# Wide attention's output product: one 512-column matmul for y high times both halves of the weights

### Which function is being tuned?

```python
q = (hidden_states @ Wq).reshape(B, Sq, H, D)
k = (encoder_hidden_states @ Wk).reshape(B, Skv, H, D)
v = (encoder_hidden_states @ Wv).reshape(B, Skv, H, D)
q = rmsnorm(q, gq)
k = rmsnorm(k, gk)
scores = jnp.einsum('bqhd,bkhd->bhqk', q, k) * scale
attn = jax.nn.softmax(scores, axis=-1)
out = jnp.einsum('bhqk,bkhd->bqhd', attn, v)
out = out.reshape(B, Sq, H * D)
return out @ Wo
...
x = x + _L1_xattn_ref(_layernorm(x, axis=-1), ctx_1024, ...)
```

### What does the change do?

For each head, y high is multiplied by the high and the low weights in one matmul of 512 columns (256 of each part, from two places of the weight tensor), which fills both halves of the bank. y low times the high weights stays a matmul of 256 columns into the left half. At the end of a tile VectorE adds the right half to the residual and then the left half, in place, the second addition waiting for the first by a semaphore.

```diff
--- before.py
+++ after.py
@@ -1236,6 +1236,10 @@
         first = self.split + h * DIM
         return self.tensor[:, part, first:first + DIM]
 
+    def product_pair(self, h):
+        first = self.split + h * DIM
+        return self.tensor[:, :, first:first + DIM]
+
     def value(self, h):
         first = self.split + h * DIM
         return self.places[:, 0, first:first + P]
@@ -1340,6 +1344,8 @@
             "s_made", "max_made", "shift_made", "exp_made", "sum_made", "rsum_made", "pn_made"))
         pt_made, pt_out, y_made, y_hi, y_lo, o_made, res_made = (sem(n) for n in (
             "pt_made", "pt_out", "y_made", "y_hi", "y_lo", "o_made", "res_made"))
+
+        low_added = sem("low_added")
 
         def tile_of(u):
 
@@ -1449,9 +1455,9 @@
                     if q == 0:
                         wait(pe, res_made, t)
                     for h in range(QUAD):
-                        for a, b in ((0, 0), (1, 0), (0, 1)):
-                            mm = pe.matmul(o_ps[:, 0:DIM], y[:, a, h, :], w.product(b, q * QUAD + h),
-                                           start=(q + h + a + b == 0), stop=(q == NQ - 1 and h == QUAD - 1 and b == 1))
+                        pe.matmul(o_ps[:], y[:, 0, h, :], w.product_pair(q * QUAD + h), start=(q + h == 0), stop=False)
+                        mm = pe.matmul(o_ps[:, 0:DIM], y[:, 1, h, :], w.product(0, q * QUAD + h), start=False,
+                                       stop=(q == NQ - 1 and h == QUAD - 1))
                     mm.then_inc(o_made, 1)
 
                 def turn_x(u):
@@ -1593,6 +1599,8 @@
                         return
                     dve.wait_ge(o_made, u.n + 1)
                     dve.wait_ge(xres_in[s], 16 * (u.j + 1))
+                    dve.tensor_tensor(xres[:, s, :], o_ps[:, DIM:2 * DIM], xres[:, s, :], ALU.add).then_inc(low_added, 1)
+                    dve.wait_ge(low_added, t + 1)
                     dve.tensor_tensor(xres[:, s, :], o_ps[:, 0:DIM], xres[:, s, :], ALU.add).then_inc(res_made, 1)
 
                 dve.wait_ge(gains_in, 32)
```

### What did one profiled run look like?

How to read it: one execution, slowest core, us unless ns; L and a number is a source line. 1 busy time by engine, 2 the same in 40 slices (tenths; PEclk the granted TensorE clock), 3 DMA queues, 4 the chain that set the end, 5 groups by cost and what they waited for, 6 DMA issues and landing times. The chain is left out here.

```text
span 1045.2 us, 20402 instructions
## 1 busy us (share of the span) xinstructions
PE 925.4 (89%) x5964; PEld 788.8 (75%) x5964; DVE 764.0 (73%) x1681; ACT 514.5 (49%) x1088; POOL 515.2 (49%) x751
## 2 busy tenths in 40 slices
PE   2899898549999999993899999999999999957997
PEld 2667676437777877772798898888888889955886
DVE  5778888337567686762788888888888888834885
ACT  3477766313434344341455555555555555523664
POOL 4779888214436365443444444444444444304664
PEclk9899999658989999997999999999999999987999
DMA  4411101063010010102000000000000000001221
GB/s 150 155 36 38 53 26 31 19 241 138 1 39 23 21 40 0 41 1 58 2 18 24 23 23 23 23 23 23 23 23 23 23 23 15 11 11 41 76 74 52
DMA packets 41650, 43.99 MB, mean 42 GB/s; under 512 B 4712, under 2 KB 39020, under 8 KB 40832
## 3 DMA queue, kind: packets, MB, share of 16 engines
q1 hardware_dynamic: 41600, 43.39, 12.7%
HBM read 34.99 MB, written 8.39 MB: 41 GB/s over the span
## 5 line engine op out<-in xcount | busy, mean ns | idle before, releaser
L1619 POOL TENSOR_TENSOR w_rnorm<-w_ssq,minus_half 128x4 f32<-128x4 f32 x128 | 127.1, 1009 | 21.7 <-DVE w_ssq L1536 19.8
L1612 POOL TENSOR_TENSOR w_pn<-w_probs,w_rsums 128x256 f32<-128x256 f32 x64 | 39.3, 615 | 179.2 <-DVE w_rsums L1544 179.2
L1404 PE MATMUL w_q_ps<-w_weights,w_xnt 128*128 128x512 f32 x384 | 106.6, 413 | 5.6 <-DVE w_qn L1552 4.6
L1453 PE MATMUL w_o_ps<-w_weights,e_weights 128*128 128x256 f32 x768 | 106.7, 288 | 1.4 <-DVE e_weights L1560 1.4
L1499 ACT CAST e_weights<-w_y_ps 128x512 fp32r<-128x512 f32 x64 | 37.6, 588 | 123.1 <-PE w_y_ps L1442 123.1
L1453 PEld LDWEIGHTS w_o_ps<-w_weights,e_weights 128*128 128x128 f32 x768 | 95.1, 189 | 1.6 <-DVE e_weights L1560 1.6
L1536 DVE TENSOR_REDUCE w_ssq<-w_squares 128x4 f32<-128x516 f32 x128 | 83.8, 685 | 11.7 <-ACT w_squares L1481 9.5
L1155 POOL TENSOR_TENSOR e_gated<-e_gated,e_spread 128x512 f32<-128x512 f32 x44 | 56.9, 1293 | 71.5 <-ACT e_spread L953 71.4
L1404 PEld LDWEIGHTS w_q_ps<-w_weights,w_xnt 128*128 128x128 f32 x384 | 68.3, 191 | 18.9 <-DVE w_qn L1552 5.7
L884 PE MATMUL e_o_ps<-e_weights,e_acts 128*128 128x256 f32 x528 | 76.1, 294 | 3.1 <-DVE e_acts L1022 3.0
L884 PEld LDWEIGHTS e_o_ps<-e_weights,e_acts 128*128 128x128 f32 x528 | 67.7, 194 | 12.2 <-issue 8.1
(11 more groups left out here) (210 smaller groups left out, 2308.4 us busy)
## 6 DMA issues: line engine op xcount, KB each, us to landing
e_weights_raw<-in_e_w_dram SPq DMA_DIRECT2D x1, 2816.0 KB, 10.4
n_xt<-in_x_dram SPq DMA_DIRECT2D x16, 128.0 KB, 2.2
n_xres<-in_x_dram SPq DMA_DIRECT2D x16, 128.0 KB, 2.1
x_scratch<-n_xres SPq DMA_DIRECT2D x16, 128.0 KB, 1.7
e_xn<-x_scratch SPq DMA_DIRECT2D x4, 512.0 KB, 3.8
w_weights_raw<-in_w_wo_dram SPq DMA_DIRECT2D x1, 2048.0 KB, 11.2
e_xres<-x_scratch SPq DMA_DIRECT2D x4, 512.0 KB, 3.9
w_weights_raw<-in_w_wq_dram SPq DMA_DIRECT2D x1, 2048.0 KB, 9.4
```

Source lines behind the costliest of these rows:

```text
L1404: mm = pe.matmul(q_ps[:], xnt[:, a, k, :], wq[:, b, k, cols], start=(a + b + k == 0), stop=(b == 1 and k == DK - 1))
L1453: mm = pe.matmul(o_ps[:, 0:DIM], y[:, a, h, :], w.product(b, q * QUAD + h), start=(q + h + a + b == 0), stop=(q == NQ - 1 and h == QUAD - ...
L1612: pool.tensor_tensor(pn[:, u.m % 2], probs[:], rsums[:, :, None].to_broadcast([P, QUAD, SEQ]), ALU.mult).then_inc(pn_made, 1)
L1619: pool.tensor_tensor(rnorm[:, i, :], ssq[:, i, :], minus_half[:].to_broadcast([P, QUAD]), ALU.pow).then_inc(rnorm_made, 1)
```

### How long did it take before?

| | before |
|---|---|
| time, median of 3 runs | 1043.59 us (1039.09 to 1045.55) |
| span of the profiled execution | 1045.2 us |
| wide attention's matmuls into o_ps, first to last start | 517.6 to 932.4 us |
| 700 to 800 us: TensorE matmul busy, granted clock | 98.42 us, 1.00 |
| 700 to 800 us: VectorE busy | 86.10 us |
| 700 to 800 us: ScalarE busy | 54.00 us |
| 700 to 800 us: GpSimd busy | 44.55 us |

### What was predicted before the run?

VectorE with its loop over GpSimd was taken to set most of the wide attention's tile period; 0.33 us for each of 16 tiles, 5.3 us, minus TensorE's 1.3 us made +4.0 us: 1047.5 us, range 1040 to 1054 us.

### What happened to the run time?

Run time went up by 0.64%.

The changed kernel takes 1047.81 us (median of 4 runs, 1047.5 to 1050.01); the kernel before, run beside it, takes 1041.85 us (4 runs, 1039.09 to 1045.55). The ratio is 1.0064, with a 95% interval of 1.0037 to 1.0091: slower by about 6 us, under one per cent but outside the noise.

A forecast was written before the change was run, and what follows sets the result against it.

The forecast's parts named there:

- VectorE sets most of the tile's period: Wide attention: VectorE with its loop over GpSimd sets most of a tile's period, and TensorE fills the rest.
- A head costs TensorE 5 ns less, 1.3 us in all: Wide attention's products on TensorE: a head falls from 417 to 412 ns, 1.3 us for 256 heads.
- The second addition costs 0.425 us and about 0.10 us for the semaphore: Tile's end on VectorE: a second add of 425 ns plus a semaphore wait of 0.10 us, 0.53 us a tile.
- VectorE has 0.2 us of slack a tile, the wait for ScalarE's squares: Wide attention: VectorE's wait for squares, 2.2 us in 11 tiles, taken as slack of 0.2 us a tile.
- The other side, TensorE being the bound and the addition hidden, at 1038.5 us: Wide attention: one matmul fewer saves TensorE at most about 20 ns a head, 5 us, with the add in slack.

### Why was the prediction right in its time, and wrong in several of its terms?

The main cause, outright: in the wide attention VectorE's own time for a tile, with its loop through GpSimd, sets the period, and the change gives it one more instruction of 0.46 us per tile. With the addition left out two tiles took 53.42 us, exactly as before the change; with the additions kept and the wide matmul taken apart again they took 54.22 us, near the changed kernel's 54.25 us; and with the addition replaced by an equally long instruction elsewhere on VectorE 54.19 us. From the first tile's final addition to the 15th's, with the granted clock at 1.00 throughout, that came to 5.1 us (372.64 to 377.74 us). The wide attention as a whole grew by 6.5 us in the two profiles (414.8 to 421.3 us, first to last product), but the other 1.4 us lie in the last tile, where TensorE's granted clock fell to 0.50 from 929.1 to 932.3 us in the changed kernel's profile and not in that of before. They are not the price of the addition, and whether the change had a part in them is open. The timed ratio of 1.0064 (1.0037 to 1.0091), 4 to 9 us, fits 5.1 us with or without them. No run made GpSimd's part of the loop faster, so how much of the period hangs on it is open too.

The prediction said 1047.5 us, range 1040 to 1054, on a sum of +4.0 us; measured were 1047.81 us, and +6.0 us between the two medians. Point by point:

- *VectorE sets most of the tile's period.* Right. It was read from the waits: VectorE waited for results that came from TensorE's side hardly ever, while TensorE waited for w_pn, which hangs on VectorE. Going by busy time one would have named TensorE: from 700 to 800 us before, its matmuls were busy 98.42 us and its weight loads 89.96 us, VectorE 86.10 us. The Trainium skill ("Perfetto Trace Analysis", Identifying the Most-Contended Engine) warns that matmul busy time is a poor measure, judges TensorE by its share of peak arithmetic and by its weight loads' busy share, and other engines by occupancy. By the weight loads, too, TensorE comes first before the change, 90% to 86%, and the runs contradict that order: TensorE's saving brought nothing and VectorE's extra work came through. VectorE's busy share leaves out the time that it stands still for rnorm, 23.9 us in 45 quads or 0.53 us a quad, the latency of its own loop through GpSimd. In the changed kernel the two shares are level, 85.69 and 86.24 us.
- *A head costs TensorE 5 ns less, 1.3 us in all, and that counts in full against the loss.* The size was near, the use of it wrong. Between starts the saving is 0.03 us a quad, 1.9 us in all, and none of it reached the end: with the wide matmul and no second addition, the wide attention took 414.7 us instead of 414.8 us. The prediction itself had named VectorE as the bound and called little of the saving on the path; it should not have subtracted the 1.3 us.
- *The second addition costs 0.425 us and about 0.10 us for the semaphore.* It costs 0.46 us from the first addition's start to the second's (701.51 to 701.97). The 0.10 us for the semaphore were taken from the gap before a reciprocal; on top of this addition's reported duration it is 0.04 us. The sum of squares, which does not wait for the addition ahead of it, starts 0.35 us after it, before its reported end.
- *VectorE has 0.2 us of slack a tile, the wait for ScalarE's squares.* This step failed. Those 2.2 us in five waits stand unchanged at 2.2 us in the changed kernel and in all four experiments, and in each of them the squares were ready before the wait began. By VectorE's queue they are the loop's jump back, which the profile put down to ScalarE. Real slack was about 0.1 us in two tiles: 2 x 0.46 us were added and 0.83 us came through. It lies one quad behind a tile's end, once in two tiles: there the step from the reciprocal's start to the next sum of squares' start shrank from 0.32 to 0.22 us. What made it longer before is open.

So the sum was 0.53 - 0.2 = 0.33 us for a tile where the steady tiles show 0.46 - 0.05 = 0.41 us. Over 16 tiles the forecast made that 5.3 us, close to the 5.1 us that the trace shows, because its errors nearly cancelled: the slack was put much too high, the semaphore too high, and the tiles at both ends gained less than the steady ones. That is luck in the sum. Then 1.3 us were taken off that the runs give no ground for, and +4.0 us came out where the medians differ by 6.0 us. The time came out nearly exact by luck again: the forecast started from 1043.59 us, and the kernel before, run again, gave 1041.85 us.

- *The other side, TensorE being the bound and the addition hidden, at 1038.5 us.* Excluded by leaving the addition out: TensorE had its full saving and the time stayed at the level of before (ratio 1.0015, 0.9986 to 1.0045). The price of this rival, 20 ns a head, was too high as well: most of it was a fixed part that no row or run shows. Measured were 0.03 us a quad, 7.5 ns a head.

### What carries over to other kernels?

Look for the engine whose waits are only for its own results, through whatever other engine they go. Here it set the period, although another was busier. Work moved off the busier engine onto it came through at nearly its full start-to-start price (0.41 of 0.46 us), and what the other engine saved turned into waiting. Before a wait is counted as slack, look at its place in the loop and at the producer's end: here one that recurred at the first instruction of the body, with its data already there, was no slack. And before the difference of two profiles is divided by the number of tiles, look at each tile and at the granted clock: 0.41 us times 16 is 6.6 us and seems to explain the 6.5 us here, but 1.4 of those are a fall of the clock in the last tile.

### What did the runs show of the hardware?

- At the jump back of the loop VectorE stood still 0.43 to 0.45 us from the end of its last instruction to the start of the next, once in two tiles, in all six kernels, and that on the engine that sets the period. That the jump is the reason was read from its queue and not tried.
- Behind a VectorE addition of 0.42 us, an addition that had to wait for it by a semaphore started 0.46 us after it, and a sum of squares that did not wait for it 0.35 us after it. The two followers are different instructions, so the 0.11 us between them are not shown to be the semaphore's alone. The Trainium skill ("VectorE: DVE Perf Modes", The DRAIN you can't avoid) reports eight copies that took the same time with a semaphore after each and with one only after the last. No run here makes that comparison.
- With ScalarE copying the right half and GpSimd adding it, one more wait on a semaphore that had been satisfied 1.9 us before stood beside 0.1 us more between two VectorE instructions (0.23 us against 0.12 us). A gap of the same size opened in that kernel where there is no new wait (0.62 us against 0.51 us from the sum of the probabilities to the reciprocal, once in two tiles), so the wait is not shown to be the cause.
- TensorE's granted clock fell from 1.00 (2.4 GHz) to 0.50 (1.2 GHz) at 929.1 us in the changed kernel and at about 935 us before, in both after TensorE had begun to stand still for microseconds at a time in the last tile. Eight matmuls of 128 columns took 1.91 us with the fall and 1.05 us without it.
- The 512-column matmul that reads its two halves from two places of the weight tensor was not slowed by that: a quad's products took 1.48 us with it and 1.51 us with three matmuls of 256 columns a head, for the same number of columns. In the changed kernel a head took 0.35 us within a quad (709.89 to 710.24), the first one 0.44 us (709.45 to 709.89).
